# Feature sums moved from VectorE to adding transfers, and a third tile of one group through the three-pass product

### What is the reference?

```python
e = jnp.stack([tbl_f[ids[:, f]] for f in range(39)], axis=1)              # 2048 x 39 x 16
z0 = einsum('bid,bjd->bdij', e, e).reshape(B, 16, 39 * 39)
cur0 = relu(einsum('bdk,kl->bld', z0, W0))                                # 128 channels
next_h, direct0 = split(cur0, 2, axis=1)                                  # 64 + 64
z1 = einsum('bid,bjd->bdij', e, next_h).reshape(B, 16, 39 * 64)
cur1 = relu(einsum('bdk,kl->bld', z1, W1))                                # 128 channels
z = concatenate([direct0, cur1], axis=1).sum(-1)                          # 192 features
h = relu(concatenate([z, dense_ctx], 1) @ W_top1 + b_top1)
h = relu(h @ W_top2 + b_top2)
y = h @ W_top3
```

### What was edited?

The odd half of the second layer is emptied by ScalarE into a tile of its own (`cur1_odd`) instead of being added by VectorE. The sums over dimensions, eight VectorE and one ScalarE instruction of each block, become ten transfers of GpSimd's queue, five for each of two chains; eight of these add to what their target holds. Each waits for the one before it in its chain to land. They are issued between the gathers of fields 24 to 38. Second-layer group 1 splits three tiles instead of two. TensorE's and ScalarE's steps of the small network move back by two to four slabs, the last block's own sums stay on VectorE for `cur1`.

```diff
-SPLIT0, SPLIT1 = [2, 0], [2, 2, 3, 2]
+SPLIT0, SPLIT1 = [2, 0], [2, 3, 3, 2]
...
+STAGES = 5
+CUR1_AT, DIRECT_AT = [24, 26, 28, 30, 32], [24, 26, 28, 36, 38]
...
+        SUM_SEM = 16 * STAGES
...
+            def add_direct(b, stage):
+                at = b % 2 * PART
+                to = feat_b[0:HALF, at:at + PART]
+                if stage == 0:
+                    pool.wait_ge(cur0_ready, 2 * b + 2)
+                    pool.dma_start(direct[0:HALF, :], direct[HALF:, :], accum_op=ALU.add).then_inc(direct_sums, 16)
+                    return
+                pool.wait_ge(direct_sums, SUM_SEM * b + 16 * stage)
+                if stage == 1:
+                    pool.dma_start(direct[0:HALF, 0:512], direct[0:HALF, 512:1024],
+                                   accum_op=ALU.add).then_inc(direct_sums, 16)
...
+                elif stage == 3:
+                    if b >= 2:
+                        pool.wait_ge(m1_done, b // 2)
+                    pool.dma_start(to, direct[0:HALF, 0:128]).then_inc(direct_sums, 16)
+                else:
+                    pool.dma_start(to, direct[0:HALF, 128:256], accum_op=ALU.add).then_inc(direct_sums, 16)
+
+            def add_cur1(b, stage):
+                at = b % 2 * PART
+                to = feat_a[:, at:at + PART]
+                if stage == 0:
+                    pool.wait_ge(cur1_both, b + 1)
+                    pool.dma_start(cur1[:, :], cur1_odd[:, :], accum_op=ALU.add).then_inc(cur1_sums, 16)
+                    return
+                pool.wait_ge(cur1_sums, SUM_SEM * b + 16 * stage)
+                if stage == 1:
+                    pool.dma_start(cur1[:, 0:512], cur1[:, 512:1024], accum_op=ALU.add).then_inc(cur1_sums, 16)
...
+            def sums(b, f):
+                if b >= 1 and f in CUR1_AT:
+                    add_cur1(b - 1, CUR1_AT.index(f))
+                if f in DIRECT_AT:
+                    add_direct(b, DIRECT_AT.index(f))
+
+            def gather_and_sum(p, b, rows_in):
+                for f in rest:
+                    gather(p, [f], lambda f: rows_in)
+                    sums(b, f)
...
-                gather(1, rest, lambda f: gathered[1])
+                gather_and_sum(1, 2 * g - 2, gathered[1])
...
-                    gather(0, rest, lambda f: gathered[0])
+                    gather_and_sum(0, 2 * g - 1, gathered[0])
+            for b in range(BLOCKS - 3, BLOCKS):
+                for f in rest:
+                    sums(b, f)
...
 # ScalarE: relu0
-                    act.wait_ge(direct_summed, b)
+                    act.wait_ge(direct_sums, SUM_SEM * b)
...
 # ScalarE: relu1
-                    act.wait_ge(feat_a_ready, b)
+                    act.wait_ge(cur1_sums, SUM_SEM * b)
                 nc.scalar.activation(cur1[:, :], acc1[:, :], ACT.Relu).then_inc(cur1_even, 1)
+            def relu1_odd(b, end):
+                act.wait_ge(used, end)
+                nc.scalar.activation(cur1_odd[:, :], acc1[:, :], ACT.Relu).then_inc(cur1_both, 1)
...
+                    if i == 0 and not first:
+                        relu1_odd(b - 1, slab_at(b, -N0))
...
 # VectorE
-            def halve_direct(b):
...
-            def sum_cur1(b, at, pairs, odd):
...
 # TensorE: mlp1
-                pe.wait_ge(feat_b_ready, blocks)
+                pe.wait_ge(direct_sums, SUM_SEM * blocks)
                 pe.wait_ge(context_in, 16 * (turn + 1))
-                pe.wait_ge(feat_a_ready, blocks)
+                pe.wait_ge(cur1_sums, SUM_SEM * blocks)
...
-                        if i == 3:
+                        if i == 7:
                             mlp1(turn, cols, blocks)
-                        if i == 6:
+                        if i == 10:
                             mlp2(turn, cols)
-                        if i == 12:
+                        if i == 14:
                             mlp3(turn, cols)
```

More of the change, by code:

```diff
@@ L67 @@
 SLOTS, HIGHS, LAG = 4, 2, 2
-Steps = namedtuple("Steps", "relu0_odd evacuate_1 halve_direct move_dsum join_direct relu1 relu0_even transpose evacuate "
+Steps = namedtuple("Steps", "relu0_odd evacuate_1 relu1 relu0_even transpose evacuate "
                    "own_shift_1 l1_even_end next_0 next_0_end next_1")
-STEPS = Steps(relu0_odd=1, evacuate_1=None, halve_direct=5, move_dsum=8, join_direct=10, relu1=9, relu0_even=13,
+STEPS = Steps(relu0_odd=1, evacuate_1=None, relu1=9, relu0_even=13,
               transpose=16, evacuate=18, own_shift_1=None, l1_even_end=8, next_0=8, next_0_end=12, next_1=20)
-FIRST_STEPS = Steps(relu0_odd=9, evacuate_1=10, halve_direct=13, move_dsum=17, join_direct=20, relu1=12, relu0_even=21,
+FIRST_STEPS = Steps(relu0_odd=9, evacuate_1=10, relu1=12, relu0_even=21,
                     transpose=25, evacuate=27, own_shift_1=4, l1_even_end=12, next_0=16, next_0_end=20, next_1=24)
+STAGES = 5
+CUR1_AT, DIRECT_AT = [24, 26, 28, 30, 32], [24, 26, 28, 36, 38]
 def splits(slabs):
@@ L130, in cin_kernel @@
         cur1 = sb("cur1", [PART, COLS])
-        dsum = sb("dsum", [PART, PART])
+        cur1_odd = sb("cur1_odd", [PART, COLS])
         w0_sb = sb("w0_sb", [K0, len(PAIRS0), CH])
@@ L147, in cin_kernel @@
         hid2 = sb("hid2", [PART, M2, PAIR])
-        small = sb("small", [PART, PAIR])
-        dsum_odd = small[0:HALF, 0:PART]
-        y_now = small[HALF:HALF + 1, :]
+        y_now = sb("y_now", [1, PAIR])
         w0b_sb = prod[0:K0, 0].rearrange("p t c -> p (t c)")[:, 0:len(PAIRS0) * CH].rearrange(
@@ L196, in cin_kernel @@
         cur1_both = sem("cur1_both")
[L197 to L204, removed]
+        direct_sums = sem("direct_sums")
+        cur1_sums = sem("cur1_sums")
+        last_feat_a = sem("last_feat_a")
         context_in = sem("context_in")
@@ L376, in load_ids @@
                 pool.dma_start(ids_now[:, p, :], ids[:, bass.ds(b * FIELDS, FIELDS)]).then_inc(ids_in[p], 16)
+            def add_direct(b, stage):
[9 more added lines that the diff above has]
+                                   accum_op=ALU.add).then_inc(direct_sums, 16)
+                elif stage == 2:
+                    pool.dma_start(direct[0:HALF, 0:256], direct[0:HALF, 256:512],
+                                   accum_op=ALU.add).then_inc(direct_sums, 16)
+                elif stage == 3:
[4 more added lines that the diff above has]
+                    pool.dma_start(to, direct[0:HALF, 128:256], accum_op=ALU.add).then_inc(direct_sums, 16)
@@ new lines, in add_cur1 @@
+            def add_cur1(b, stage):
[8 more added lines that the diff above has]
+                    pool.dma_start(cur1[:, 0:512], cur1[:, 512:1024], accum_op=ALU.add).then_inc(cur1_sums, 16)
+                elif stage == 2:
+                    pool.dma_start(cur1[:, 0:256], cur1[:, 256:512], accum_op=ALU.add).then_inc(cur1_sums, 16)
+                elif stage == 3:
+                    if b >= 2:
+                        pool.wait_ge(m1_done, b // 2)
+                    pool.dma_start(to, cur1[:, 0:128]).then_inc(cur1_sums, 16)
+                else:
+                    pool.dma_start(to, cur1[:, 128:256], accum_op=ALU.add).then_inc(cur1_sums, 16)
@@ L423, in relu0 @@
                                      ACT.Relu).then_inc(cur0_ready, 1)
-            def move_dsum(b):
-                act.wait_ge(direct_summed, b + 1)
-                nc.scalar.activation(dsum_odd, dsum[HALF:, :], ACT.Copy).then_inc(dsum_odd_ready, 1)
             def relu1(b):
@@ L497, in body @@
                         round_high(slabs, i, slab_at(b, 0), split_at(b))
+                    if i == 0 and not first:
+                        relu1_odd(b - 1, slab_at(b, -N0))
                     if i == steps.relu0_odd:
                         relu0(b, 1, slab_at(b, 8 if first else 0), first)
-                    if i == 6 and turn is not None:
-                        hidden1(turn, cols)
                     if i == steps.evacuate_1:
                         evacuate(1)
[L504 to L507, removed]
                     if i == steps.relu1:
                         relu1(b)
+                    if i == 10 and turn is not None:
+                        hidden1(turn, cols)
+                    if i == 12 and turn is not None:
+                        hidden2(turn, cols)
                     if i == steps.relu0_even and more_h:
                         relu0(b + 1, 0, slab_at(b, steps.next_0_end))
-                    if i == 14 and turn is not None:
+                    if i == min(16, len(slabs) - 1) and turn is not None:
                         score(turn, cols, at)
@@ L675, in add_last, with body @@
                     nc.vector.tensor_tensor(feat_a[:, PART:], cur[:, 0:128], cur[:, 128:256],
-                                            ALU.add).then_inc(feat_a_ready, 1)
-            def body(b, pair, more_h=True, odd=False):
+                                            ALU.add).then_inc(last_feat_a, 1)
+            def body(b, more_h=True):
                 slabs, steps = slabs_of(b), steps_of(b)
                 first = fixed(b, 0)
```

(14 more changed lines are left out.)

### What does the profiler show before the change?

The page is one execution under the profiler, slowest core; times in us unless marked ns, Lnnn a source line. Parts: engine busy times, 40 slices in busy tenths (PEclk is TensorE's granted clock), DMA queues, the critical chain, the costliest instruction groups (busy, mean ns, idle before and its releaser), DMA issues.

```text
span 1600.2 us, 15402 instructions
## 1 busy us (share of the span) xinstructions
PE 1471.0 (92%) x4560; PEld 839.7 (52%) x4560; DVE 1428.4 (89%) x1097; ACT 485.8 (30%) x513; POOL 1013.5 (63%) x642
## 2 busy tenths in 40 slices
PE   0168999999999999999999999999999999999999
PEld 0024555565555555565555655555555655556555
DVE  0247999989999899999999899998999999998996
ACT  0012333333332333233332323333332332333232
POOL 7778888888888778685868868686786830000000
PEclk9989999999999999999999999999999999999999
DMA  3676778967777767776787676767777666775520
GB/s 96 128 160 158 187 174 200 232 138 175 168 170 167 187 169 163 170 166 152 175 188 190 145 169 164 174 162 180 173 166 178 150 162 159 184 191 143 118 59 0
DMA packets 112621, 255.68 MB, mean 160 GB/s; under 512 B 23667, under 2 KB 54108, under 8 KB 112566
## 3 DMA queue, kind: packets, MB, share of 16 engines
q1 hardware_dynamic: 92132, 249.68, 63.6%
q0 software_dynamic: 20416, 5.43, 3.8%
q10 hardware_dynamic: 18, 0.01, 0.0%
HBM read 236.40 MB, written 18.62 MB: 159 GB/s over the span
## 4 chain that ended last, share of the span: by engine, by line
PE 67%; DVE 18%; issue 8%; POOL 2%; DMA 2%; SPq 1%; ACT 0%; DVEq 0%; POOLq 0%; ACTq 0%
PE acc L762 39%; DVE prod L548 9%; PE acc L772 9%; PE acc L768 8%; PE acc L769 8%; DVE low L568 6%; POOL emb L370 2%; PE ps_m L796 2%; DMA shift_x<-x_dram 1%; DVE cur L614 1%; PE ps_m L788 1%; PE ps_m L786 1%; SPq L247 1%; DVE cur L619 1%; PE ps_m L803 0%
## 5 line engine op out<-in xcount | busy, mean ns | idle before, releaser
L370 POOL DMA_INDIRECT emb<-in_tbl,ids_now x624 | 1005.0, 1611 | 282.4 <-issue 187.2
L762 PE MATMUL acc<-prod,w_sb 128*128 128x512 f32 (+1 forms) x2056 | 941.7, 596 | 33.9 <-DVE prod L558 18.9
L548 DVE TENSOR_TENSOR prod<-tile_x,tile_h 128x1280 f32<-128x1280 f32 x512 | 739.0, 1490 | 59.9 <-PE acc L772 32.8
L485 ACT ACTIVATE high<-prod 128x1024 fp32r<-128x1024 f32 (+1 forms) x318 | 363.7, 1144 | 934.7 <-PE acc L772 673.6
L762 PEld LDWEIGHTS acc<-prod,w_sb 128*128 128x128 f32 (+1 forms) x2056 | 389.1, 190 | 406.4 <-issue 365.7
L568 DVE TENSOR_TENSOR low<-prod,high 128x1024 fp32r<-128x1024 f32 (+1 forms) x318 | 423.4, 1332 | 1.5 <-ACT high L485 1.5
L768 PE MATMUL acc<-high,w_high 128*128 128x512 f32 (+1 forms) x700 | 403.7, 577 | 0.0
L542 DVE TENSOR_TENSOR prod<-shift_x 117x1536 f32<-117x1536 f32 x127 | 256.8, 2023 | 30.6 <-PE acc L772 27.4
L769 PE MATMUL acc<-high,w_low 128*128 128x512 f32 (+1 forms) x700 | 275.7, 394 | 0.0
L772 PE MATMUL acc<-low,w_high 128*128 128x512 f32 (+1 forms) x700 | 221.7, 405 | 39.0 <-DVE low L568 38.3
L768 PEld LDWEIGHTS acc<-high,w_high 128*128 128x128 f32 (+1 forms) x700 | 132.1, 189 | 93.0 <-issue 71.5
(11 more groups left out here) (50 smaller groups left out, 208.0 us busy)
## 6 DMA issues: line engine op xcount, KB each, us to landing
tile_x<-x_dram SPq DMA_DIRECT2D x160, 512.0 KB, 9.3
shift_x<-x_dram SPq DMA_DIRECT2D x480, 156.0 KB
tile_h<-h_dram SPq DMA_DIRECT2D x128, 512.0 KB, 7.6
emb<-in_tbl,ids_now POOLq DMA_INDIRECT x624, 2.4
h_dram<-next_h SPq DMA_DIRECT2D x32, 256.0 KB, 4.9
x_dram<-emb_t SPq DMA_DIRECT2D x30, 256.0 KB, 2.5
x_dram<-emb_t SPq DMA_DIRECT2D x32, 56.0 KB, 2.1
w_sb<-in_w SPq DMA_DIRECT2D x1, 704.0 KB, 7.8
```

What stands on the lines that cost most here:

```text
L370: nc.gpsimd.indirect_dma_start(out=emb[:, p, f * DIM:(f + 1) * DIM], out_offset=None, in_=tables[f], in_offset=bass.IndirectOffsetOnAxis(a ...
L485: nc.scalar.activation(high[0:rows, part, 0:slab.split, :], prod[0:rows, slot, tiles, :], ACT.Copy).then_inc(high_made, 1)
L548: last = nc.vector.tensor_tensor(prod[:, slot, :, piece:piece + PIECE], tiles[:, :, cols], h[:, u:u + 1, cols].broadcast_to([PART, XT, PIE ...
L762: last = nc.tensor.matmul(acc, w, prod[0:rows, slot, c, :], start=slab.first and c == 0, stop=slab.last and not slab.split and c == many - 1)
```

### How long did it take before?

| what | value |
|---|---|
| median of 3 runs (lowest, highest) | 1601.79 us (1601.15, 1603.61) |
| profiled execution, its span | 1602.04 us, 1600.2 us |
| mean granted TensorE clock | 0.995 |
| busy: TensorE, VectorE, ScalarE, GpSimd | 1471.0, 1428.4, 485.8, 1013.5 us |
| mean DMA load over the span | 160 GB/s |
| between 600 and 696 us: TensorE, VectorE, ScalarE, GpSimd busy | 93.17, 94.51, 30.67, 73.84 us of 96 |
| VectorE's sums of features: L614, L586, L619, L591, L624, L599, L607, L631 | 18.3, 11.1, 10.3, 6.8, 6.3, 4.7, 4.6, 4.4 us in all |
| GpSimd, one issue of a plain transfer (L376) | mean 590 ns |
| GpSimd, one gather (L370), 39 in each block | mean 1611 ns, and 0.30 us between two |

### What was expected?

VectorE and TensorE were taken to share the bound (busy 94.5 and 93.2 of 96 us). Late sums cost 10 to 12 us in about 13 blocks, relief included, some 120 us more: 1720 us, range 1595 to 1840.

### Faster or slower?

The kernel now needs 21.3% more time.

The kernel with the change took 1945.08 us (median of 4 runs, 1937.35 to 1947.92), beside 1602.1 us for the kernel before. The ratio is 1.2132 with a 95% interval of 1.2095 to 1.2169: slower by 343 us.

The account below looks back on a forecast made before the run.

Parts of the forecast that it names:

- The sums come too late for `relu1`: GpSimd's queue: `cur1` transfers start only behind field 24's gather, making `relu1` 17 us late; the delay returns each block.
- The `cur1` chain ends 76 us behind the transposes: GpSimd: transposes free the buffer at 753.2; last transfer issued behind field 32 (822.3), chain ends near 829.
- About 6 us of the wait are hidden: ScalarE's roundings stop; TensorE and VectorE go on until their slots are used up, hiding about 6 us.
- 10 to 12 us on each of about 13 blocks: Whole kernel: net delay per block with VectorE's and TensorE's relief included, some 120 us more.
- VectorE's relief: VectorE loses about 66 us of sums, gains 34 us of subtraction: 32 us net; 20 to 30 us saved without new waits.
- The strongest way to the other side: GpSimd: gathers speed up, the 12 us first one vanishes, sums land in time: 1575 us; chance of faster 0.14.
- the whole ring: Loop of gathers, sums, `relu1` and transposes, which release the next gathers; claimed longer than a block's 93 us.

### Why the direction was right and the size wrong

The main cause: the sums moved to GpSimd stand behind 25 gathers in its queue, and ScalarE (`relu1`, which empties the second layer's even half, and `relu0`) and TensorE (the first product of the small network) wait for them. The next gathers wait for the transposes of the same block, so the delay returns in each block. With the gathers left out and all ten transfers kept, the kernel took 1601.4 us (0.9994 of the kernel before, 0.9984 to 1.0004): all 343 us are gone. With the same transfers issued eight gathers sooner it took 1789.2 us, up to sixteen sooner 1694.6 to 1717.3 us. The transfers alone, without the third split tile, took 1922.2 us.

Point by point. A block runs here from ScalarE's copy right behind the transposes to the next such copy; the small network runs in the even block of each pair.

- *The sums come too late for `relu1`, and the delay doesn't fade, since the next gathers start from the delayed transposes.* This held. `relu1` waited 355.3 us in 13 blocks, and a pair of blocks took 233.5 us instead of 186.1.
- *The `cur1` chain ends 76 us behind the transposes, later if the 512 KB addition is slow.* Too early by 4 to 7 us: `relu1` ran 80.2 us behind the copy in an even block (833.26 to 913.42) and 82.8 us in an odd one (954.98 to 1037.77). In the even block the gathers up to field 24 ended 59.5 us behind the copy, where the forecast had 50.3, read from an odd block; the even block of the kernel before had 59.0. In the odd block the gathers were on time, but GpSimd stood 5.4 us for the landing of the 512 KB addition (11.3 us) and 5.4 us for that of the 256 KB one; the sum had nothing for either.
- *About 6 us of the wait are hidden, as TensorE and VectorE go on until their slots are used up.* With it the transposes come 26 us behind `relu1`, 32 as before less 6. This is the step that failed most: in an even block it took 41.6 us. Hiding needs TensorE free to go on, but the same diff moves the first product of the small network to step 7 of each even block, where TensorE itself waits for the sums (142.7 us in 6 waits) with steps 8 and 9 still ahead of it: nothing is hidden. And the network's work, which lay ahead of `relu1`, now lies behind it: without gathers, when nothing waits, the stretch took 39.3 us in an even block where the kernel before took 32.8, so 6.6 us of it are this work and only 2.2 us are lost beyond it. In an odd block it took 29.0 us, and 32.9 without gathers: 3.9 us hidden. With that product put behind step 9 the stretch took 36.0 us in an even block and the kernel 1917.9 us, 27 us less.
- *10 to 12 us on each of about 13 blocks.* Measured: 24 us for a steady block. The forecast's own terms give 9 (76 and 26 us less a block of 93); the later end of the chain adds 5.5 and the stretch from `relu1` to the transposes 9.3 (35.3 us, the mean of both kinds of block, instead of 26). On top came 49 us in block 0, where `relu0` waited 48.3 us for the `direct` sums, and 32 us in block 1, which the forecast counted like any other. With 11 more blocks at 24 us (264 us) that makes 345 us, beside 343 measured and some 120 forecast (13 blocks of 10 to 12 us would have been 130 to 156).
- *VectorE's relief saves 20 to 30 us if nothing new waits.* It saves nothing over the kernel: without gathers the change and the kernel before took 1601.4 and 1601.3 us. TensorE left little to gain: before, it was busy 94.9 of the 95.8 us of an even block and 87.5 of the 90.3 us of an odd one (VectorE 90.0 and 88.2). The even block stayed as it was and the odd one shortened by 1.1 us, while block 1, where `relu1` waits for the sums without gathers too, grew by 6.6 us. The third tile takes back a part: an odd block near the end, where no gathers are left, took 90.3 us before, 87.1 with the transfers alone and 89.3 with the tile, 2.1 us for four subtractions of 1759 instead of 1225 ns.

The strongest way to the other side, gathers that speed up by themselves, didn't come: they took 1480 ns on average instead of 1611, and the long first one of a block is still there (14.7 us in an even block, 7.8 in an odd one).

TensorE's clock adds a little. Its granted clock was 0.58 of full speed in a stretch in which TensorE stood still and 0.64 in the 6 us behind it, so mostly at the lower of its two levels (1.2 of 2.4 GHz), and 1.00 after that. Three stretches of the kernel after: length, then busy us of TensorE, its weight loads, VectorE, ScalarE and GpSimd, granted clock, DMA share, GB/s.

```profile
890.00:913.00 23.00, 0.00 (x0) 0.00 (x0) 1.90 (x2) 0.00 (x0) 18.81 (x18) 0.58 0.45 69
913.00:919.00 6.00, 5.53 (x17) 4.56 (x18) 0.00 (x0) 1.97 (x2) 3.07 (x4) 0.64 0.06 6
919.00:925.00 6.00, 6.00 (x18) 3.14 (x17) 2.78 (x2) 1.57 (x4) 3.47 (x4) 1.00 0.67 171
```

It is a consequence of the wait, worth some 2 us in an even block, an estimate from the small network's pairs of matmuls: the first took 1.06 us, the last 0.60 us.

What stays open: with the sums issued up to sixteen gathers sooner, 94 to 116 us remained. The change without gathers lost nothing, which speaks for the shared queue there too, but no run shows how they divide between gathers that hold up sums and sums that hold up gathers.

### What carries over to other kernels?

Work that is moved to an idle-looking queue inherits that queue's order and its waits: what counts is not how busy the engine is (GpSimd 63%) but when the last instruction ahead of the new one ends, and who waits for the result. If that waiter also releases what the queue works on next, a delay returns each round, and it pays to add up the whole ring before the change. Where a diff moves a second consumer of the same result (here the small network on TensorE), it decides whether the wait can be hidden at all, and the distance between two steps must be read with the consumer in its new place. The Trainium skill, "DMA: Bandwidth & Descriptors", section "SWDGE vs HWDGE vs iDMA", says that a transfer that adds can be issued from GpSimd only; no run here tried another engine.

### What did the runs show of the hardware that was not expected?

- A dependent chain of additions by transfers, 512, 256 and 128 KB, then a copy and an addition of 64 KB each, took about 28.5 us from the first issue to the last landing (779.19 to 805.57 in the change without gathers, plus some 2 us), with only the other chain's transfers beside it in GpSimd's queue. In the even block of the kernel after, where TensorE, VectorE and ScalarE stood still all the while, it took 20.7 us (892.71 to `relu1` at 913.42), gathers between included. VectorE's four instructions for the same `cur1` sums took 2.6 us of its time in each block (1220 + 689 + 423 + 292 ns).
- The same 512 KB addition landed in 4.8 to 4.9 us in the even blocks from 2 to 12 of the kernel after, and in 10.7 to 11.9 us in the odd blocks between them. While it was under way the core's DMA moved 130 GB/s in the even block shown (892.7 to 897.6), with TensorE, VectorE and ScalarE standing still, and 239 GB/s in the odd one (1005.3 to 1016.6), with TensorE and VectorE at work. That the other transfers slow it is likely, but was not tested alone.
- In a steady block of the kernels before and after, the first gather took 7.8 to 14.7 us, behind a wait of 10 us or more for the transposes; the others took 0.9 to 3.0 us. The wait alone doesn't decide it: without the third split tile a first gather took 3.1 us behind a wait of 31.8 us, and with the sums issued up to sixteen gathers sooner 1.8 us behind one of 1.0 us. The cause was not looked for.
